# A second product over five tiles: the derived tile's probabilities merged into its two children ahead of it

### What does this kernel compute?

```python
# x: (64, 256, 64, 25); C2 = 128; POOL sizes 1, 4, 8, 16
def psp(feats):                       # means over windows of T, for every v
    n, c, t, v = feats.shape
    f = feats.reshape(n * v, c, t)
    outs = []
    for s in PSP_SIZES:
        p = f.reshape(n * v, c, s, t // s).mean(axis=-1)
        outs.append(p.reshape(n, c, s * v))
    return jnp.concatenate(outs, axis=-1)
...
g_x = psp(conv1x1(x, g_w, g_b))                       # 128 x 725
phi = g_x
g_perm = jnp.swapaxes(g_x, 1, 2)
theta = conv1x1(x, theta_w, theta_b).reshape(B, C2, T * V)
theta = jnp.swapaxes(theta, 1, 2)                     # 1600 x 128
f = jnp.einsum('bnc,bcs->bns', theta, phi)
f = jax.nn.softmax(f, axis=-2)                        # over the 1600 positions
y = jnp.einsum('bns,bsc->bnc', f, g_perm)
y = jax.nn.softmax(y, axis=-2)
y = jnp.swapaxes(y, 1, 2).reshape(B, C2, T, V)
y = conv1x1(y, W_w, W_b)
z = y + x
inv = jax.lax.rsqrt(bn_var + eps)
z = (z - bn_mean[None, :, None, None]) * (inv * bn_gamma)[None, :, None, None] + bn_beta[None, :, None, None]
return jax.nn.relu(z)
```

### What was edited?

Where column j of the derived tile is the mean of column j of tile 0 and column j of tile 1, its part of y is p5 * (g0 + g1) / 2 over its own sum. So ScalarE multiplies the derived tile's exponentials by ratio = 0.5 * zsum(child) / zsum(derived), once for each child, into scaled_probs, and GpSimd adds that into the probabilities of tiles 0 and 1, by halves of 800 positions. The second product then runs over tiles 0 to 4 alone, in parts of (2, 3), (4) and (0, 1) for a chunk; for the last batch the part (0, 1) comes first. VectorE's addition of the scores of tiles 0 and 1 also halves them and takes their maximum in the same instruction. The order on TensorE, VectorE, ScalarE and GpSimd is moved to suit.

```diff
     ST = -(-S // P)
     SR = -(-S // ST)
     SP = ST * SR
-    GT = 2
-    GC = ST // GT
+    LOTS = ((0, 1), (2, 3), (4,), (5,))
+    Y_PARTS = ((2, 3), (4,), (0, 1))
+    LAST_Y_PARTS = ((0, 1), (2, 3), (4,))
+    GC = len(Y_PARTS)
     GROUPS = NC * GC
     BY_CHUNKS = (0, 3)
     BANK = 512
-    assert CW <= BANK and N == NC * CW and ST == GC * GT
+    assert CW <= BANK and N == NC * CW
...
             return GROUPS * b + (LAST_ORDER if b == LAST else IN_ORDER).index((c, GC - 1)) + 1
-        def lot_tiles(lot):
-            return range(GT * lot, GT * lot + GT)
-        def wait_probs(engine, b, lot):
-            engine.wait_ge(probs_ready, 2 * (MADE * b + min(lot_tiles(lot)[-1] + 1, MADE)))
-            if DERIVED in lot_tiles(lot):
-                engine.wait_ge(derived_probs_ready, 2 * (b + 1))
+        def y_part(b, q):
+            return (LAST_Y_PARTS if b == LAST else Y_PARTS)[q]
+        def sum_order(b):
+            return (0, 3, 1, 2) if b == LAST else (0, 1, 2, 3)
+        def sums_through(b, lot):
+            return len(LOTS) * b + sum_order(b).index(lot) + 1
         block = ctx.enter_context(nc.Block())
...
                 nc.gpsimd.tensor_tensor(phi_lo[:, b % 2, cols], phi[:, cols], phi_hi[:, b % 2, cols].bitcast(F32),
                                         ALU.subtract).then_inc(phi_lo_ready, 1)
+            def merge(b, half):
+                cols = chunk(2 * half, 2)
+                for t in range(2):
+                    pool.wait_ge(scaled_ready, 4 * b + 2 * half + t + 1)
+                    nc.gpsimd.tensor_tensor(probs[0:SR, b % 2, t, cols], probs[0:SR, b % 2, t, cols],
+                                            scaled_probs[0:SR, t, cols], ALU.add).then_inc(merged, 1)
             def end_of_first():
                 quads(1)
                 coarse_phi(1)
                 pair_lower(2, 0)
                 save_phi_lo(1)
                 pair_lower(2, 1)
+                merge(0, 0)
+                merge(0, 1)
             def phase(p):
                 quads(p + 1)
                 coarse_phi(p + 1)
                 save_phi_lo(p + 1)
+                merge(p, 0)
+                merge(p, 1)
                 pair_lower(p + 2, 0)
                 pair_lower(p + 2, 1)
+            def closing():
+                merge(LAST, 0)
+                merge(LAST, 1)
             pool.wait_ge(bn_step, 1)
...
                 if b < LAST and c >= 2 and q == 0:
                     pe.wait_ge(y_saved, 4 * b + c - 1)
+                tiles = y_part(b, q)
                 if c == 0:
-                    wait_probs(pe, b, q)
-                    pe.wait_ge(gT_scaled_ready, GC * b + q + 1)
+                    lot = [t in tiles for t in range(ST)].index(True) // 2
+                    pe.wait_ge(gT_scaled_ready, GC * b + lot + 1)
+                if 0 in tiles and c % 2 == 0:
+                    pe.wait_ge(merged, 4 * b + 2 * (c // 2 + 1))
                 dst = y_chunk_ps(b, c)
-                for t in lot_tiles(q):
+                for t in tiles:
                     mm = nc.tensor.matmul(dst, gT_scaled[0:SR, t * P:(t + 1) * P], probs[0:SR, b % 2, t, chunk(c)],
-                                          start=(t == 0), stop=(t == ST - 1))
+                                          start=(q == 0 and t == tiles[0]),
+                                          stop=(q == GC - 1 and t == tiles[-1]))
                 mm.then_inc(group_used, 1)
             def y_groups(b, groups):
...
                 y_group(p - 1, 0)
                 out_part(p - 2, 3)
                 y_group(p - 1, 1)
+                y_group(p - 1, 2)
                 scores(p, 1)
-                y_group(p - 1, 2)
                 y_group(p - 1, 3)
                 y_group(p - 1, 4)
                 y_group(p - 1, 5)
+                y_group(p - 1, 6)
                 scores(p, 2)
-                y_group(p - 1, 6)
                 y_group(p - 1, 7)
                 y_group(p - 1, 8)
+                y_group(p - 1, 9)
                 scores(p, 3)
-                y_group(p - 1, 9)
                 y_group(p - 1, 10)
                 y_group(p - 1, 11)
+                next_g(p + 1)
                 scores(p, 4)
-                next_g(p + 1)
                 next_theta(p + 1, 0)
                 next_theta(p + 1, 1)
                 out_part(p - 1, 0)
...
                 act.wait_ge(derived_max_ready, b + 1)
                 for half in range(2):
                     sums = probs[0:SR, b % 2, DERIVED, chunk(2 * half, 2)]
-                    nc.scalar.activation(sums, sums, ACT.Exp, bias=neg_max[0:SR, DERIVED:DERIVED + 1], scale=0.5,
+                    nc.scalar.activation(sums, sums, ACT.Exp, bias=neg_max[0:SR, DERIVED:DERIVED + 1],
                                          accum_out=zhalf[0:SR, half, DERIVED:DERIVED + 1]
                                          ).then_inc(derived_probs_ready, 1)
+            def scale_derived(b, half):
+                act.wait_ge(ratio_ready, b + 1)
+                if b > 0 and half == 0:
+                    act.wait_ge(merged, 4 * b)
+                cols = chunk(2 * half, 2)
+                for t in range(2):
+                    nc.scalar.activation(scaled_probs[0:SR, t, cols], probs[0:SR, b % 2, DERIVED, cols], ACT.Identity,
+                                         scale=ratio[0:SR, t:t + 1]).then_inc(scaled_ready, 1)
             def y_exponentials(b):
                 act.wait_ge(ymax_ready, b + 1)
...
                 save_gT(1)
                 derived_exponentials(0)
                 exponentials(1, 0)
+                scale_derived(0, 0)
+                scale_derived(0, 1)
                 exponentials(1, 1)
             def phase(p):
...
                 save_gT(p + 1)
                 relu(p - 1, 0)
                 relu(p - 1, 1)
+                scale_derived(p, 0)
                 exponentials(p + 1, 0)
+                scale_derived(p, 1)
                 relu(p - 1, 2)
                 exponentials(p + 1, 1)
                 relu(p - 1, 3)
...
                 before = LAST - 1
                 exponentials(LAST, 2)
                 derived_exponentials(LAST)
+                scale_derived(LAST, 0)
+                scale_derived(LAST, 1)
                 y_exponentials(before)
                 y_hi(before, 0)
                 exponentials(LAST, 3)
...
                 def derive(half):
-                    nc.vector.tensor_tensor(derived_sums(b, half), score_units(b, 1)[half][0:SR, :, 0:CW],
-                                            derived_sums(b, half), ALU.add).then_inc(derived_ready, 1)
+                    nc.vector.tensor_tensor_reduce(
+                        derived_sums(b, half), score_units(b, 1)[half][0:SR, :, 0:CW], derived_sums(b, half),
+                        scale=0.5, scalar=LEAST, op0=ALU.add, op1=ALU.max,
+                        accum_out=derived_half_max[0:SR, half:half + 1]).then_inc(derived_ready, 1)
                 half_maximum(0)
                 if t == 1:
...
             def derived_maximum(b):
                 dve.wait_ge(derived_ready, 2 * (b + 1))
-                if b > 0:
-                    dve.wait_ge(derived_max_ready, b)
-                nc.vector.tensor_reduce(derived_max[0:SR, 0:1], probs[0:SR, b % 2, DERIVED, :], AX.X, ALU.max,
-                                        negate=True).then_inc(derived_max_step, 1)
-                dve.wait_ge(derived_max_step, b + 1)
-                nc.vector.tensor_scalar(neg_max[0:SR, DERIVED:DERIVED + 1], derived_max[0:SR, 0:1], 0.5, None,
-                                        ALU.mult).then_inc(derived_max_ready, 1)
+                nc.vector.tensor_reduce(neg_max[0:SR, DERIVED:DERIVED + 1], derived_half_max[0:SR, :], AX.X, ALU.max,
+                                        negate=True).then_inc(derived_max_ready, 1)
             def save_y(b, c):
...
             def sum_halves(b, lot):
-                wait_probs(dve, b, lot)
-                span = slice(lot_tiles(lot)[0], lot_tiles(lot)[-1] + 1)
+                if lot == 3:
+                    dve.wait_ge(derived_probs_ready, 2 * (b + 1))
+                else:
+                    dve.wait_ge(probs_ready, 2 * (MADE * b + LOTS[lot][-1] + 1))
+                span = slice(LOTS[lot][0], LOTS[lot][-1] + 1)
                 nc.vector.tensor_tensor(zsum[0:SR, span], zhalf[0:SR, 0, span], zhalf[0:SR, 1, span],
                                         ALU.add).then_inc(zsum_ready, 1)
             def invert_sums(b, lot):
-                span = slice(lot_tiles(lot)[0], lot_tiles(lot)[-1] + 1)
-                dve.wait_ge(zsum_ready, GC * b + lot + 1)
+                span = slice(LOTS[lot][0], LOTS[lot][-1] + 1)
+                dve.wait_ge(zsum_ready, sums_through(b, lot))
                 nc.vector.reciprocal(zinv[0:SR, span], zsum[0:SR, span]).then_inc(zinv_ready, 1)
+            def merge_ratio(b):
+                dve.wait_ge(zinv_ready, sums_through(b, 3))
```

(37 more changed lines are left out.)

### Where does the old version spend its time?

How to read it: one execution, slowest core, us unless ns; L and a number is a source line. 1 busy time by engine, 2 the same in 40 slices (tenths; PEclk the granted TensorE clock), 3 DMA queues, 4 the chain that set the end, 5 groups by cost and what they waited for, 6 DMA issues and landing times.

```text
span 341.6 us, 3726 instructions; the slowest of 8 cores (338.3 to 341.6 us)
## 1 busy us (share of the span) xinstructions
PE 324.0 (95%) x1280; PEld 236.4 (69%) x1280; DVE 225.4 (66%) x443; ACT 182.0 (53%) x309; POOL 56.8 (17%) x84
## 2 busy tenths in 40 slices
PE   2778979999999999999999999999999999999996
PEld 0467667768767686767866696777866687677655
DVE  1479866767775876667775887567776785757430
ACT  0427752279342975269433875259534773754335
POOL 1170501015010420006010330107010310000000
PEclk9989989999999999999999999999999999999999
DMA  6970000000640024400550024400610021101304
GB/s 174 286 259 0 3 0 1 2 0 0 240 114 32 0 101 142 145 0 1 187 160 38 2 96 145 146 0 0 213 77 0 0 86 60 49 0 50 144 0 192
DMA packets 10642, 26.85 MB, mean 79 GB/s; under 512 B 1536, under 2 KB 2688, under 8 KB 10624
## 3 DMA queue, kind: packets, MB, share of 16 engines
q1 hardware_dynamic: 9504, 26.22, 22.6%
q10 hardware_dynamic: 1120, 0.40, 0.6%
HBM read 13.51 MB, written 13.11 MB: 78 GB/s over the span
## 4 chain that ended last, share of the span: by engine, by line
PE 86%; DVE 5%; DMA 4%; issue 2%; ACT 2%; ACTq 1%; DVEq 0%
PE pair_b L539 33%; PE f_ps L513 8%; PE f_ps L514 8%; PE f_ps L515 8%; PE f_ps L539 5%; PE pair_b L472 5%; PE pair_a L472 5%; DMA Ww_sb<-in_W_wT 4%; PE pair_a L453 3%; PE pair_b L561 2%; PE pair_b L563 1%; PE pair_b L562 1%; PE f_ps L462 1%; DVE half_max L932 1%; PE pair_a L561 1%
## 5 line engine op out<-in xcount | busy, mean ns | idle before, releaser
L539 PE MATMUL pair_b<-probs,gT_scaled 121*128 121x400 f32 x336 | 118.2, 499 | 0.0
L777 ACT ACTIVATE probs<-f_ps,neg_max 121x800 f32<-121x800 f32 x72 | 66.1, 924 | 95.2 <-DVE neg_max L945 95.2
L539 PEld LDWEIGHTS pair_b<-probs,gT_scaled 121*128 121x128 f32 x336 | 63.5, 190 | 39.6
L932 DVE TENSOR_REDUCE half_max<-f_ps 121x1 f32<-121x800 f32 x56 | 55.4, 990 | 37.5 <-PE f_ps L515 35.4
L513 PE MATMUL f_ps<-theta_hi,phi_hi 128*121 128x400 f32 x144 | 59.1, 410 | 2.5 <-DVE theta_lo L906 1.9
L514 PE MATMUL f_ps<-theta_lo,phi_hi 128*121 128x400 f32 x144 | 51.2, 356 | 0.0
L515 PE MATMUL f_ps<-theta_hi,phi_lo 128*121 128x400 f32 x144 | 50.9, 353 | 0.0
L513 PEld LDWEIGHTS f_ps<-theta_hi,phi_hi 128*121 128x121 f32 x144 | 27.1, 188 | 7.6 <-issue 2.1
L472 PE MATMUL pair_b<-x_ring,tw_sb 128*128 128x400 f32 x64 | 25.0, 535 | 6.8 <-DMA tw_sb<-in_theta_wT 6.8
L514 PEld LDWEIGHTS f_ps<-theta_lo,phi_hi 128*121 128x121 f32 x144 | 27.2, 189 | 4.0 <-issue 3.8
L813 ACT ACTIVATE x_ring<-x_ring,bn_c,bn_a 128x800 f32<-128x800 f32 x28 | 28.7, 1050 | 2.3 <-DVE x_ring L1029 2.3
(11 more groups left out here) (119 smaller groups left out, 468.3 us busy)
## 6 DMA issues: line engine op xcount, KB each, us to landing
x_ring<-in_x SPq DMA_DIRECT2D x32, 400.0 KB, 4.5
out<-x_ring SPq DMA_DIRECT2D x30, 400.0 KB, 2.8
out<-x_ring SPq DMA_DIRECT2D x4, 200.0 KB, 2.0
tw_sb<-in_theta_wT ACTq DMA_DIRECT2D x1, 128.0 KB, 6.0
gw_sb<-in_g_wT ACTq DMA_DIRECT2D x1, 128.0 KB, 7.8
Ww_sb<-in_W_wT ACTq DMA_DIRECT2D x1, 128.0 KB, 12.2
gb_sb<-in_g_b ACTq DMA_DIRECT2D x1, 0.5 KB, 8.6
tb_sb<-in_theta_b ACTq DMA_DIRECT2D x1, 0.5 KB, 10.5
```

The source lines that it names most:

```text
L539: mm = nc.tensor.matmul(dst, gT_scaled[0:SR, t * P:(t + 1) * P], probs[0:SR, b % 2, t, chunk(c)], start=(t == 0), stop=(t == ST - 1))
L777: nc.scalar.activation(probs[0:SR, b % 2, t, chunk(2 * half, 2)].rearrange("p (c n) -> p c n", c=2), score_units(b, t)[half][0:SR, :, 0:CW ...
L932: op = nc.vector.tensor_reduce(halves[:, half:half + 1], scores, AX.XY, ALU.max)
```

### What were the times without the change?

| | |
|---|---|
| time, median of 3 (lowest to highest) | 345.01 us (344.78 to 346.09) |
| profiled execution: its own time, span of its slowest core | 343.66 us, 341.6 us |
| PE busy | 324.0 us (95%), 1280 instructions |
| DVE busy | 225.4 us (66%) |
| ACT busy | 182.0 us (53%) |
| POOL busy | 56.8 us (17%) |
| chain that ended last | PE 86%; DVE 5%; DMA 4%; issue 2%; ACT 2% |

### What happened to the run time?

The edit cost 4.1% of the run time.

The changed kernel took 359.02 us (median of 4, 356.93 to 360.89) against 344.89 us of the kernel before (median of 4): ratio 1.0406, 95% interval 1.0354 to 1.0459. It is some 14 us slower where 6 us less had been forecast.

A forecast was written before the change was run, and what follows sets the result against it. TensorE's matmul stream was taken to set the pace; 8.4 (five steady batches) - 2.8 (first) + 0.7 (seventh) + 2.7 (eighth) = 9.0 us, less a third, about 6 us gained: 339.0 us, range 334.5 to 344.5.

The forecast's parts named there:

- The third that the forecast took off for unseen waits: Whole kernel: a third off the summed 9.0 us gain, for waits between engines that single-instruction rows don't show, leaving about 6 us.
- TensorE sets the pace, and 64 records of 0.336 us leave it: Second product, six tiles to five: 384 matmul records become 320, 21.5 us off the path, 2.69 us a batch.
- The steady wait: Steady phases: first half merged at 168.0, TensorE there at 167.1, a stall of about 1.0 us; gain 1.7 us a batch.
- The first batch: First batch: next batch's maxima and exponentials precede the scaling; merge done near 56, TensorE stalls 5.5 us, net 2.8 us lost.
- The end: Last two batches: seventh gains about 0.7 us, four scalings being ahead of its y exponential; eighth keeps its 2.7 us.
- The forecast's own case for no gain: GpSimd additions at 2.3 us: stall 2.4 us a phase, first batch loses 4 us, time about 346 us; slower 0.10.
- The fused sum and maximum: VectorE's fused sum and maximum: removes a pass that holds up nothing, so counted as nothing.

### Why was the prediction wrong?

The cause of the slowdown is that TensorE, which had no idle time in the steady phases, now waits for the merge in seven batches. With the wait taken away and every scaling and addition kept, the kernel took 338.72 us instead of 359.02: 20.3 us, more than the whole loss of 14. The second cause is the place of the next image's g: with g put back behind the fifth tile's scores it took 351.35 us, and 5.7 us of that gain lie in the six phases. The forecast put the wait too low and the moved g at nothing. In a steady phase the records free 2.69 us; the wait takes 1.97, the moved g 1.55 and a new wait for a saved chunk 0.3, which makes a loss of 1.1 us, as measured (40.0 us instead of 38.9), where a gain of 1.7 had been forecast. The third that the forecast took off for unseen waits was 3 us in all.

- **TensorE sets the pace, and 64 records of 0.336 us leave it: right.** The records went, and with neither the wait nor the moved g in the way the kernel took 330.44 us against 344.24 before, 13.8 us of the 21.5 forecast as removed. Most of the other 7.7 us are new waits: 0.55 us a phase for ScalarE's exponentials, 0.3 us a phase for a saved chunk, and 2.1 us near the end.

- **The steady wait: foreseen, but mis-sized at about 1.0 us a phase; it measured 2.0.** (The six records around it took 3.68 us, and 1.71 us without the wait.) The forecast took an addition on GpSimd at about 1.55 us, from an addition of as many elements that took 1.52. It measured 1.89 us, and two of them stand in the chain: 0.7 us. The ratio came ready 0.04 us after the start of the phase's first y group (171.58 against 171.54), where 0.3 us ahead of it had been forecast: 0.3 us more. Half of that was a slip of reading: the ratio was timed in the timeline and TensorE in the chain of waits, which has the same groups 0.16 us later (166.44 against 166.28). The Trainium skill says in "GPSIMD Engine Reference", 4.1 Engine selection, that an elementwise operation with two inputs is about twice as slow on GpSimd as on VectorE. The trace agrees: VectorE added 121x800 in 0.98 us in the kernel before (one operand in PSUM), GpSimd took 1.89.

- **The moved g: overlooked, about 1.5 us a phase (1.0 us net when it is put back).** The forecast priced the added work and not the order that was moved beside it. With g a tile earlier, the engines that feed on it run earlier, and GpSimd's phi_lo (a subtraction that the next scores need) started at 163.94 us, 0.12 us ahead of VectorE's y_lo. y_lo then took 2.23 us and ended 0.86 us after phi_lo; before, VectorE came first by 0.42 us, y_lo took 0.98 us, and GpSimd's instruction grew to 1.92 us, at no cost. TensorE's output product waits for y_lo (4.5 us in six waits), and before it for a theta_lo that was held up behind VectorE's Ww_lo (0.94 us in the mean instead of 0.48). With g put back, y_lo was at 0.98 us and phi_lo at 1.68 to 1.9 us as before. This is what the Trainium skill tells in "SBUF — State Buffer", Who interferes with whom: a VectorE instruction with two SBUF inputs and a GpSimd instruction that reads SBUF exclude each other, and the one that starts first holds the other off. The trace agrees with it in both orders.

- **The first batch: the wait was right, the clock was missed.** Forecast were a wait of 5.5 us and a net loss of 2.8; the first phase lost 8.0. Against the run without the wait, its first ten records and twelve score matmuls took 14.88 us instead of 5.74: 6.2 us of wait, and 2.9 us because TensorE then ran at its lower clock of 1.2 GHz (the four records behind the wait took 2.20 us up to the scores, where four such records take 1.11 in a later phase, and the scores took 4.33 us instead of 2.54; the granted clock from 45 to 60 us was 0.66). The wait itself:

```profile
53.82 3.00 PE L567 MATMUL pair_b<-probs,gT_scaled 121*128 121x400 f32 x4 [6.17 <-POOL probs L416]
```

  With the ratio and the scalings put ahead of the second batch's maxima and exponentials the longest wait was 1.7 us on the slowest core, the granted clock 0.91, and the kernel took 352.67 us. With g put back as well: 346.18, level with the kernel before but for 0.4%.

- **The end: 3.4 us of gain were forecast, and 0.3 us were lost.** The forecast charged the seventh batch some 2.0 us of its 2.7 for the scalings and the eighth nothing. The seventh's wait for the merge was of that size: with that wait taken away the stretch from the last transposes took 1.9 us less. Not in the sum were two things. TensorE waits 2.0 us for the last batch's exponentials. In the chain of waits of the changed kernel, the four scalings are ahead of these on ScalarE, for 3.2 us, with the seventh batch's y exponential right behind them:

```profile
310.43 3.18 ACT scaled_probs L828 x4
313.61 0.25 issue
313.86 1.72 ACT y_sb L833 x2
```

  And behind that wait the granted clock fell on five of the eight cores, on which the stretch took 62.2 us, against 60.5 on the three others and 61.9 before: 1.7 us. A core of each kind from 320 to 330 us (core 5, then core 0; the clock is the third number from the end):

```profile
320.00:330.00 10.00, 10.00 (x34) 6.62 (x34) 7.10 (x16) 3.28 (x6) 0.00 (x0) 0.86 0.10 41
```

```profile
320.00:330.00 10.00, 10.00 (x42) 7.29 (x41) 8.43 (x17) 4.52 (x7) 0.00 (x0) 1.00 0.10 41
```

  The 2.0 and the 1.7 us are the difference between forecast and measurement here. Both are read from the traces alone; no run moved those scalings, so that they make the wait is not shown.

- **The forecast's own case for no gain had the right mechanism, but not the size.** It was that additions on GpSimd would cost 2.3 us each and bring the time to 346 us. They took 1.89 us and the time was 359, since the clock, the moved g and the end were not in that sum.

- **The fused sum and maximum costs what the plain sum did, as assumed:** 0.98 us a half, and 0.08 us to read the maximum. No run tried it by itself.

A wait of 0.3 us a phase also came in where a y group, now one place earlier, waits for VectorE to save a chunk of y (14 records took 4.67 us, where 10 without such a wait took 3.07 and four more would add 1.34). That was read from the trace and not tried.

### What carries over to other kernels?

Work taken off the busiest engine is paid back at once if that engine must then wait for a chain over three others: lay the chain's end (ratio, scaling, two additions: 5 us here) beside the time at which the busy engine arrives, with the slowest credible row for each step, and put the dependent group later in the order than that. Where a change also moves an instruction, follow what that instruction releases: here a g made one tile earlier turned round who came first on VectorE and GpSimd, and cost about 1.5 us a phase. A first and a last iteration have their own order and are summed by themselves.

### What did the runs show of the hardware?

- The order of two instructions 0.1 us apart decides which engine pays: y_lo on VectorE took 2.23 us behind GpSimd's phi_lo, and 0.98 us ahead of it, when phi_lo took 1.68 to 1.92 us instead of 1.37 in the mean.
- GpSimd's additions of 800 elements were not all alike: 1.52 us for the quad sums (128x800, both inputs strided in one tile) and 1.89 us for the merge (121x800, from two tiles). Why is open.
- A TensorE that stood for some 6 us (5.8 to 6.2) came back at half its clock on all eight cores, for about 6 us on core 5. Waits of 1.7 us, one in each phase, left the granted clock at 1.00. Between these it went either way: behind a wait of 2.0 us near the end it fell on five of eight cores, and behind one of 2.9 us, in the two runs with the first batch's merge ahead, on two of eleven.
